# Scores of the next group's first batch ahead of the output projection of the group before

### What does this kernel compute?

```python
def _L0_xattn_ref(hidden_states, memory_tokens, memory_mask, norm_w, wq, wk, wv, wo, wg):
    ...
    x = rmsnorm(hidden_states, norm_w)
    q = (x @ wq.T).reshape(B, L, NH, HD)
    k = (memory_tokens @ wk.T).reshape(B, M, NH, HD)
    v = (memory_tokens @ wv.T).reshape(B, M, NH, HD)
    attn = jnp.einsum('blhd,bmhd->bhlm', q, k) * scale
    attn = jnp.where(memory_mask[:, None, None, :], attn, -jnp.inf)
    attn = jax.nn.softmax(attn, axis=-1)
    attn = jnp.nan_to_num(attn, nan=0.0)
    out = jnp.einsum('bhlm,bmhd->blhd', attn, v).reshape(B, L, C)
    out = out @ wo.T
    gate = jax.nn.sigmoid(x @ wg.T)
    return gate * out
...
    x = x + _L0_xattn_ref(_layernorm(x, axis=-1), ...)
    x = x + _L0_ffn_ref(_layernorm(x, axis=-1), ...)
```

### What was edited?

In the groups before the last, the output projection no longer stands at the group's end: it follows the first scores of the next group. The value chunks and the back transposes of the group before move one batch later, the four gate chunks all follow the fourth batch's scores, and the statistics of the next group's input stand behind the last inverse. The first group splits the output weight behind its gate chunks, and the last group splits the ffn gate weight there. The diff, with ScalarE's first part left out:

```diff
--- before.py
+++ after.py
@@ -274,8 +274,8 @@
 
         def first_splits(b):
 
-            return {0: [("wg", 0), ("wg", 1)], 1: [("wg", 2), ("wg", 3)],
-                    2: [("wo", 0), ("wo", 1)], 3: [("wo", 2), ("wo", 3)]}[b]
+            return {0: [("wg", 0), ("wg", 1)], 1: [("wg", 2), ("wg", 3)], 2: [],
+                    3: [("wo", 0), ("wo", 1), ("wo", 2), ("wo", 3)]}[b]
 
         def ctx_tile(geo, c):
 
@@ -652,44 +652,54 @@
 
                 def body(g, last):
 
-                    mm_uses[:] = [("q", KD - 1), ("q", KD)] if is_first(g) else [("o", KD * g - 1), ("o", KD * g)]
-                    for b in range(2):
+                    mm_uses[:] = [("q", KD - 1), ("q", KD)] if is_first(g) else [("q", KD * g + KD - 1),
+                                                                                 ("q", KD * g + KD)]
+                    batch_scores(g, 0)
+                    if is_first(g):
+                        project_v(tail, g, 0)
+                    else:
+                        pe.wait_ge(mix_kept, GB * g)
+                        for m in range(KD):
+                            project_o(g - 1, m)
+                    for b in (1, 2):
                         batch_scores(g, b)
-                        project_v(tail, g, 2 * b)
-                        if b:
-                            turn_half(g, 0, 0)
+                        if not (is_first(g) and b == 1):
+                            project_v(tail, g, 2 * b - 2)
                         if not is_first(g):
-                            turn_back(g - 1, 2 * b)
-                        project_v(tail, g, 2 * b + 1)
-                        if b:
-                            turn_half(g, 0, 1)
+                            turn_back(g - 1, 2 * b - 2)
+                        turn_half(g, b - 1, 0)
+                        project_v(tail, g, 2 * b - 1)
+                        turn_half(g, b - 1, 1)
                         if not is_first(g):
-                            turn_back(g - 1, 2 * b + 1)
-                    mix_batch(g, 0)
-                    for b in range(2, GB):
-                        batch_scores(g, b)
-                        project_g(g, 2 * b - 4)
-                        turn_half(g, b - 1, 0)
-                        if last:
-                            if b == 2:
-                                pe.wait_ge(x1_ready, GB * g)
-                            turn_x2(0, 2 * b - 4)
-                        project_g(g, 2 * b - 3, 0, 6)
-                        turn_half(g, b - 1, 1)
-                        project_g(g, 2 * b - 3, 6)
-                        if last:
-                            turn_x2(0, 2 * b - 3)
+                            turn_back(g - 1, 2 * b - 1)
                         mix_batch(g, b - 1)
+                    batch_scores(g, 3)
+                    project_g(g, 0)
+                    turn_half(g, 2, 0)
+                    if last:
+                        pe.wait_ge(x1_ready, GB * g)
+                        turn_x2(0, 0)
+                    project_g(g, 1)
+                    turn_half(g, 2, 1)
+                    if last:
+                        turn_x2(0, 1)
+                    project_g(g, 2)
+                    mix_batch(g, 2)
+                    if last:
+                        turn_x2(0, 2)
+                    project_g(g, 3)
+                    if last:
+                        turn_x2(0, 3)
                     n = g + 1
                     if not last:
 
                         turn_x(n, 0, None if is_first(g) else g - 1)
                         project_k(tail, n, 0)
+                        turn_half(g, 3, 0)
                         turn_x(n, 1)
-                        turn_half(g, 3, 0)
                         project_k(tail, n, 1)
+                        turn_half(g, 3, 1)
                         turn_x(n, 2)
-                        turn_half(g, 3, 1)
                         project_k(tail, n, 2)
                         mix_batch(g, 3)
                         turn_x(n, 3)
@@ -709,11 +719,9 @@
                         turn_x2(1, 2)
                         gate(0, 3)
                         turn_x2(1, 3)
-                    pe.wait_ge(mix_kept, GB * g + GB)
-                    for m in range(KD):
-                        project_o(g, m)
-                    if last:
-
+                        pe.wait_ge(mix_kept, GB * g + GB)
+                        for m in range(KD):
+                            project_o(g, m)
                         for b, bank in enumerate((ps_tr, ps_pt[:, 0, :], ps_pt[:, 1, :], ps_s[:, 0, :])):
                             turn_back(g, b, bank)
 
...
+                    raise_half(g, 3, 0)
+                    keep_g(g, 0)
+                    keep_half(g, 2, 0)
+                    raise_half(g, 3, 1)
+                    if last:
+                        keep_x2(0, 0)
+                    keep_g(g, 1)
+                    keep_half(g, 2, 1)
+                    if last:
+                        keep_x2(0, 1)
+                    keep_g(g, 2)
+                    keep_batch(g, 2)
+                    if last:
+                        keep_x2(0, 2)
+                    keep_g(g, 3)
+                    if last:
+                        keep_x2(0, 3)
+                        for k in range(KD):
+                            split_high("fg", k, tail.v_tiles * NG)
                     if is_first(g):
-                        act.wait_ge(low_made["wg"], KD)
-                    keep_batch(g, 0)
-                    for b in range(2, GB):
-                        raise_half(g, b, 0)
-                        keep_g(g, 2 * b - 4)
-                        keep_half(g, b - 1, 0)
-                        if last:
-                            keep_x2(0, 2 * b - 4)
-                        raise_half(g, b, 1)
-                        keep_half(g, b - 1, 1)
-                        keep_g(g, 2 * b - 3)
-                        if last:
-                            keep_x2(0, 2 * b - 3)
-                        keep_batch(g, b - 1)
-                        if is_first(g):
-                            for name, k in first_splits(b):
-                                split_high(name, k)
-                        if last and b == 2:
-                            for k in range(KD):
-                                split_high("fg", k, tail.v_tiles * NG)
+                        for name, k in first_splits(3):
+                            split_high(name, k)
...
@@ -1409,47 +1427,56 @@
 
                 def body(g, last):
                     n = g + 1
-                    for b in range(2):
+                    shift_half(g, 0, 0)
+                    shift_half(g, 0, 1)
+                    if not is_first(g):
+                        gate_output(g - 1, 0)
+                        gate_output(g - 1, 1)
+                    invert_half(g, 0, 0)
+                    if not is_first(g):
+                        gate_output(g - 1, 2)
+                    invert_half(g, 0, 1)
+                    if not is_first(g):
+                        gate_output(g - 1, 3)
+                    if is_first(g):
+                        for name, k in first_splits(0):
+                            split_low(name, k)
+                    for b in (1, 2):
                         shift_half(g, b, 0)
                         shift_half(g, b, 1)
-                        for k in range(2):
-                            invert_half(g, b, k)
-                            if not is_first(g):
-                                add_to_x(g - 1, 2 * b + k, ps_tr)
+                        if b == 2:
+                            keep_batch_low(g, 0)
                         if not is_first(g):
-                            statistics1(g - 1, 2 * b)
-                            statistics1(g - 1, 2 * b + 1)
+                            add_to_x(g - 1, 2 * b - 2, ps_tr)
+                        invert_half(g, b, 0)
+                        invert_half(g, b, 1)
+                        if not is_first(g):
+                            add_to_x(g - 1, 2 * b - 1, ps_tr)
+                            statistics1(g - 1, 2 * b - 2)
+                            statistics1(g - 1, 2 * b - 1)
                         if is_first(g):
                             for name, k in first_splits(b):
                                 split_low(name, k)
+                        if last and b == 2:
+                            normalise2(0, 0)
+                            normalise2(0, 1)
+                    shift_half(g, 3, 0)
+                    shift_half(g, 3, 1)
+                    keep_batch_low(g, 1)
                     if last:
-                        normalise2(0, 0)
-                        normalise2(0, 1)
-                    else:
-                        statistics(n, 0)
-                    for b in range(2, GB):
-                        shift_half(g, b, 0)
-                        shift_half(g, b, 1)
-                        if last:
-                            keep_x2_low(0, 2 * b - 4)
```

(140 more changed lines are left out.)

### What does the profiler show before the change?

One profiled execution on the slowest core, in us unless ns is written; L12 is line 12 of the kernel. 1 busy time (PEld: TensorE's weight loads), 2 busy tenths in 40 slices (PEclk: granted clock), 3 DMA queues, 4 the chain that ended last, 5 costly groups with the idle time before them and its releaser, 6 DMA issues.

```text
span 451.0 us, 8052 instructions
## 1 busy us (share of the span) xinstructions
PE 374.2 (83%) x3037; PEld 285.0 (63%) x3038; DVE 262.9 (58%) x507; ACT 169.4 (38%) x353; POOL 129.6 (29%) x124
## 2 busy tenths in 40 slices
PE   1799786699988699988889998899978998995441
PEld 0377576479767569867758966889943553544320
DVE  3373988711789930498950299963643324315996
ACT  1144464341334442144533034753122123217993
POOL 1101431410243301043321043450053411224875
PEclk9999999899999999999999999999988999995555
DMA  6783040000010000001000002004791000010333
GB/s 242 247 181 76 1 160 0 2 1 0 1 52 17 2 0 1 0 0 65 0 0 0 0 1 94 1 1 165 266 430 82 1 0 0 0 36 0 93 92 110
DMA packets 6561, 27.35 MB, mean 61 GB/s; under 512 B 1158, under 2 KB 1286, under 8 KB 5246
## 3 DMA queue, kind: packets, MB, share of 16 engines
q1 hardware_dynamic: 6526, 26.90, 17.7%
HBM read 23.58 MB, written 3.28 MB: 60 GB/s over the span
## 4 chain that ended last, share of the span: by engine, by line
PE 56%; DVE 25%; issue 9%; ACT 7%; POOL 1%; DVEq 1%; ACTq 0%; DMA 0%; POOLq 0%
PE ps_mm L459 33%; DVE probs_t L1329 5%; PE ps_mm L775 4%; PE ps_heads L802 3%; PE ps_heads L591 3%; DVE probs_t L1339 3%; PE ps_heads L822 3%; DVE kv_arena L1331 3%; ACT c_arena L1165 2%; DVE st L1367 2%; ACT kv_arena L1174 2%; DVE st L1206 2%; PE ps_tr L474 2%; PE ps_heads L643 1%; PE ps_pv L605 1%
## 5 line engine op out<-in xcount | busy, mean ns | idle before, releaser
L1700 POOL TENSOR_TENSOR kv_arena<-kv_arena,probs_t 100x720 f32<-100x720 f32 x32 | 46.8, 1463 | 52.0 <-DVE probs_t L1344 51.0
L979 ACT ACTIVATE kv_arena<-kv_arena 100x720 f32<-100x720 f32 x32 | 25.6, 801 | 81.2 <-DVE kv_arena L1331 81.2
L1668 POOL TENSOR_TENSOR ctx_l<-c_arena,ctx_h 128x360 fp32r<-128x360 f32 x16 | 14.2, 897 | 133.1 <-ACT ctx_h L957 133.1
L459 PE MATMUL ps_mm<-c_arena,wkv_arena 128*128 128x360 f32 x128 | 42.6, 480 | 0.0
L1352 DVE SCALAR_TENSOR_TENSOR t_arena<-t_arena,ps_mm 128x400 f32<-128x400 f32 x16 | 9.1, 571 | 57.1 <-PE ps_mm L459 57.1
L591 PE MATMUL ps_heads<-ident,kv_arena 100*90 100x100 f32 x256 | 27.5, 250 | 15.0 <-DVE kv_arena L1331 15.0
L591 PEld LDWEIGHTS ps_heads<-ident,kv_arena 100*90 100x90 f32 x256 | 23.0, 123 | 20.7 <-issue 9.3
L1329 DVE TENSOR_REDUCE probs_t<-ps_heads 100x8 f32<-100x720 f32 x32 | 28.8, 901 | 8.8 <-PE ps_heads L577 8.6
L459 PEld LDWEIGHTS ps_mm<-c_arena,wkv_arena 128*128 128x128 f32 x128 | 23.9, 196 | 11.8 <-issue 1.1
L920 ACT ACTIVATE t_arena<-ps_mm,half_gate_b 128x400 f32<-128x400 f32 (+1 forms) x16 | 9.5, 595 | 56.1 <-PE ps_mm L459 30.5
L1331 DVE TENSOR_TENSOR kv_arena<-ps_heads,probs_t 100x720 f32<-100x720 f32 x32 | 29.0, 907 | 1.1
(11 more groups left out here) (181 smaller groups left out, 891.1 us busy)
## 6 DMA issues: line engine op xcount, KB each, us to landing
w_arena<-in_d SPq DMA_DIRECT2D x1, 4096.0 KB, 13.4
kv_arena<-in_d SPq DMA_DIRECT2D x1, 4096.0 KB, 14.1
out<-kv_arena SPq DMA_DIRECT2D x16, 200.0 KB
c_arena<-in_ctx_tail SPq DMA_DIRECT2D x4, 720.0 KB, 5.1
x<-in_x SPq DMA_DIRECT2D x1, 2400.0 KB
wkv_arena<-in_wk SPq DMA_DIRECT2D x1, 1024.0 KB, 8.4
a_arena<-in_wq SPq DMA_DIRECT2D x1, 1024.0 KB, 9.9
stage<-in_wv SPq DMA_DIRECT2D x1, 1024.0 KB, 12.4
```

The costliest lines, as they stand in the source:

```text
L459: mm = pe.matmul(bank[0:rows, 0:cols], lhs, rhs, start=(n == 0), stop=(n == len(mats) - 1))
L979: act.activation(w, w, ACT.Exp, scale=SCALE).then_inc(raised, 1)
L1668: pool.tensor_tensor(ctx_l[c % 2][:, :, 0:rows], raw, ctx_h[c % 2][:, :, 0:rows].bitcast(F32), ALU.subtract).then_inc(ctx_low_made, 1)
L1700: pool.tensor_tensor(w, w, inv, ALU.mult).then_inc(divided, 1)
```

### How long did it take before?

| | |
|---|---|
| time, median of 3 runs | 455.29 us (451.69 to 458.22) |
| the profiled execution | 452.78 us, span 451.0 us, mean granted clock 0.94 |
| TensorE busy | 374.2 us, 83% |
| VectorE busy | 262.9 us, 58% |
| ScalarE busy | 169.4 us, 38% |
| GpSimd busy | 129.6 us, 29% |
| the chain that ended last | PE 56%, DVE 25%, issue 9%, ACT 7% |

### Did it help?

New time over old: 1.013, so slower.

| | before | after |
|---|---|---|
| median | 456.75 us (10 runs, 451.69 to 461.83) | 459.72 us (10 runs, 458.38 to 462.11) |
| ratio after to before | | 1.013, 95% interval 1.009 to 1.017 |
| span of the profiled execution | 451.0 us | 457.1 us |
| mean granted clock | 0.94 | 0.926 |
| the chain that ended last | PE 56%, DVE 25%, ACT 7%, POOL 1% | PE 69%, DVE 11%, ACT 6%, POOL 4% |

The ratio leaves out four executions of the kernel before at 460.0 to 461.8 us, as long as those of the changed kernel, which its median still holds; no trace shows where they lose their time. By the ratio the change costs about 5.9 us (0.013 of 455 us), the profiled spans differ by 6.1 us.

A forecast was written before the change was run, and what follows sets the result against it. VectorE was to bound the kernel from first scores to the next input's transpose, TensorE from there to the next scores; -6.5 - 4 + 12.5 = +2 us gave 457.3 us, range 450 to 464.

The forecast's parts named there:

- the last group's term: Last group, holding two projections and all gate chunks after its fourth scores: ffn gate starts near 51 us, 12.5 us later.
- The first group, predicted 6.5 us gained: First group: it loses the output projection and gets the splits of its weight at the end, 6.5 us gained.
- The middle groups, predicted 2 us gained in each: Two middle groups: moving the projection behind the next group's first scores gains an estimated 2 us each, 4 together.
- about 46: First scores to next input's first transpose: 40.0 us grow to about 46 through gate products, waits and late statistics.
- without a gap: From a group's first scores to the next input's first transpose, 187.48 to 227.47 us: VectorE runs gapless and bounds the kernel.
- an estimate of 23.5: Next input's first transpose to next scores: 31.5 us become about 23.5, less 9 for the projection, plus 1 for a copy.
- The other side: Middle groups: VectorE finds its work ready, only gate products are added, 5 us gained in each; 450 us, no separate chance given.

### Why was the prediction right?

It forecast 457.3 us within 450 to 464, no change by 2%, as the sum of three terms: 6.5 us gained in the first group, 4 in the two middle ones, 12.5 lost in the last, together 2 us slower. The measured change is a ratio of 1.013, about 5.9 us to the slower side, and 6.1 us by the profiled spans: within 2%, on the right side and by the mechanism that was forecast, a last group that pays more than the others give. But the sum came out 4.1 us short. The step that failed was the last group's term: it ended where the ffn gate starts, and the gate phase behind that lost another 2.6 us. The first group gave 1.4 us less than forecast and the middle ones 0.3, the gate came 0.6 us later than forecast, and the start and the end, outside the sum, gave 0.8 us back.

**The main cause.** In the last group the changed kernel splits the ffn gate weight behind the last input transpose instead of beside the third batch's scores. TensorE then waits 6.4 us for it, 5.1 us of which are GpSimd's four low parts, and comes out of the wait at a granted clock of 0.50. With the split alone put back into its old slot the changed kernel took 453.59 us instead of 459.72, and its ratio to the kernel before was 1.000 (0.996 to 1.004). With the split alone moved late in the kernel before, that kernel became slower by a ratio of 1.031 (1.016 to 1.045). Without the late split the change neither gains nor loses: by the trace, 9.8 us gained in the first three groups stand against 8.0 us lost in the last ahead of its gate and 2.4 us behind the last projection.

**The last group, predicted 12.5 us later at the ffn gate: right.** The gate started 51.9 us after the group's first scores instead of 38.7, 13.1 us more. 5.1 us of this were the split, as the run without the late split started it at 46.8 us. The other 8.0 us fit the second output projection: it moved out of the third group's end, where hardly anything ran beside it, but here it lies on TensorE's path again (8.95 us for 48 products), and little of it is hidden: without the late split TensorE works 43.2 us between the first scores and the gate, against 34.6 us in the kernel before. No run took the projection out of the last group, so this share is argued and not shown.

GpSimd was the dear place for this work: four low parts of 128x512 took 5.11 us, while VectorE made the four of the output weight, of the same shape, in 2.50 us. No run moved them to VectorE, though it stood idle from 297.9 to 308.5 us. The Trainium skill, GPSIMD Engine Reference, section "Engine selection", puts elementwise work with two inputs on GpSimd at about twice VectorE's time; the trace agrees, with 2.0 times.

**What the prediction left out: the gate phase itself.** It took the stretch of the four gate chunks, from the gate's start to the last output projection, for unchanged. It took 15.4 us instead of 12.8, since the granted clock was 0.50 for the first 4.5 us of it. With added products that kept TensorE busy through the wait, the wait stayed as it was, the clock stayed at 1.00 and the phase took 12.8 us. The Trainium skill, TensorE: Matmul & The Clock Gate, section "What's actually happening", has two levels, 1.2 GHz when idle and 2.4 GHz when busy; the trace agrees, with 0.50 behind the wait and 1.00 from 309.0 us on.

**The first group, predicted 6.5 us gained: 5.1 us.** The projection left it, but the split of the output weight, now behind the gate chunks, stands in the chain with 0.53 us on ScalarE and 2.50 us on VectorE ahead of the next input's normalisation, so that its first transpose came 45.4 us after the first scores instead of 42.8. The forecast left 1.5 us for this: 8 us, by which the stretch behind the transpose was to shrink, less the 6.5.

**The middle groups, predicted 2 us gained in each: 0.8 and 2.8 us.** That their sum, 3.7 us, comes close to the forecast 4 is in part luck. The stretch from a group's first scores to the next input's transpose, which VectorE bounds, went from 40.0 to 45.4 and 45.1 us; the prediction had about 46. It had called VectorE without a gap there, while it was busy 36.6 of the 40.0 us. In the third group four gate products of 0.57 us came in; VectorE's busy time rose to 38.1 us and its idle time from 3.4 to 7.0 us, in waits for TensorE's scores, products and transposes and for GpSimd; the second batch's scores now start 9.9 us after the first instead of 7.5. The stretch behind it went from 31.5 to 25.3 and 23.6 us, against an estimate of 23.5; in the second group the first key chunk, behind a wait of 1.9 us, ran at a granted clock of 0.61 and took 3.99 us instead of 2.45, while with the added products, behind a wait of the same length, it took 2.45 us. So a projection of 9 us that left an uncontested place bought 0.8 and 2.8 us: in the stretch that took it in, VectorE was busy 36.6 and TensorE 33.3 of 40.0 us already.

**The other side**, 450 us, asked that VectorE find its work ready in the middle groups. It did not: 5.1 to 5.4 us of growth where 2.3 would have done. With the 5 us per group that the prediction named for this case, its sum would have given 451.3 us.

### What carries over to other kernels?

Before work is moved into the next iteration of a loop, look at the last iteration: what it still has to do beside the moved work, and whether a preparation that used to lie beside other work (here a weight split on two engines) now stands ahead of its first use. Move a preparation by when its input lands and which engines are idle then: here the weight had landed 13 us before its split began. And cost a wait on TensorE with the slower products that follow it, not by its length alone.

### What did the runs show of the hardware?

The stretch behind the last projection differed by up to 2.9 us, though no run changed anything in it, and most of that is TensorE's clock. Behind a pause of TensorE in the first of the feed-forward part's four steps the same 32 products follow; from the timelines of the kernel before, the changed kernel, and the runs with the split early, TensorE busy, and the split late in the kernel before:

```profile
339.32 4.99 PE L802 MATMUL ps_heads<-w_arena,c_arena 128*32 128x512 f32 x32
```

```profile
345.65 3.64 PE L810 MATMUL ps_heads<-w_arena,c_arena 128*32 128x512 f32 x32
```

```profile
338.14 6.18 PE L810 MATMUL ps_heads<-w_arena,c_arena 128*32 128x512 f32 x32
```

```profile
341.86 5.34 PE L812 MATMUL ps_heads<-w_arena,c_arena 128*32 128x512 f32 x32
```

```profile
347.09 6.11 PE L802 MATMUL ps_heads<-w_arena,c_arena 128*32 128x512 f32 x32
```

From 3.64 to 6.18 us lie 2.5 of the 2.9 us that the run with the early split lost there against the changed kernel. The granted clock over these products was 1.00 in the changed kernel and 0.58 with the split early (0.72, 0.68 and 0.59 in the other three). In the changed kernel the clock had fallen earlier: it was 0.50 from 339.0 to 341.0 us, through the first of the 12 products of the gate chunk ahead of the pause; these took 3.1 us, and a wait of 1.20 us followed. With the split early these 12 took 2.5 us at 1.00, a wait of 2.70 us followed, and the clock fell behind it. What decides where it falls was not tried out; a gain of 3 us in the middle of this kernel may thus arrive at its end in part only, and the span of a single trace says less of it than the stretch that was changed.
